# Writing out the 32-iteration loop of a cross attention, with constant waits and addresses on every engine

## The chip, the cores and the metric

The kernel runs on one core of one Trainium2 chip. The metric is the time of one execution on the device, in microseconds (us). Three runs of the kernel before took 3264.92, 3265.86 and 3261.26 us; their median is 3264.92.

## The reference

One decoder layer in float32, batch 4, 512 query tokens of width 1024. Three residual blocks follow each other, each behind a layer norm: a causal self attention with rotary embedding (32 heads of 32), a cross attention against 1601 context tokens, and a feed-forward block that picks 8 of 256 memory slots by a router. The change lies in the cross attention alone:

```python
N_HEADS, N_KV_HEADS, N_REP, HEAD_DIM = 32, 8, 4, 32
xq = q.reshape(b, s, 8, 4, 32)            # the normed x; no projection here
xk = k.reshape(b, t, 8, 32)               # keys and values are both the context, t = 1601
scores = einsum('bsgrd,btgd->bgrst', xq, xk) / sqrt(32) + mask
out = einsum('bgrst,btgd->bsgrd', softmax(scores), xv)
x = x + out.reshape(b, s, 1024)
```

So each of 4 batches has 8 groups; a group has 4 heads that share the same 1601 keys and values.

## The kernel before

The program is five stages, one after the other, each with a hand-written instruction list for every engine: `a` (norm, projections, rotary), `b` (self attention), `c` (output projection and next norm), `d` (the cross attention, the one that changes) and `e` (the feed-forward block, whose second half is written as `f`). Between stages all engines meet.

**Stage d's work.** An iteration `it` is one group of one batch, so there are 32. It has 16 score tiles, numbered `n`: 4 query blocks of 128 rows (`qt`) times 4 heads (`j`). The four tiles of one `qt` are called a unit here; there are 128 units. Per tile TensorE computes scores in two halves of 804 keys (tile `d_SC`, line 1118, two matmuls a half); VectorE adds the mask, moves the half to SBUF (`d_prob`) and keeps a running minimum (line 1283, the scores are negated); ScalarE takes the exponential over all 1608 columns with its row sum (line 1218); TensorE transposes twelve 128x128 chunks (line 1135) into three PSUM banks, four at a time; ScalarE copies the first and third group to SBUF (line 1229), VectorE the second (line 1294). The thirteenth, short chunk is done once per unit for all four heads (lines 1142 and 1235). One unit later TensorE multiplies by the values (lines 1157 and 1161, tile `d_O`), ScalarE copies `d_O` out (line 1242, once per unit), TensorE transposes that back (line 1171), VectorE sums and scales it (lines 1303 to 1311) and GpSimd adds the residual (line 1080). GpSimd also prepares the next iteration's keys (lines 1089 to 1094), and SyncE issues the loads and the store.

**What sets the order.** Nothing is planned at run time: each engine executes its list in order, and counting semaphores hold it until what it needs is done. `X.wait_ge(sem, value)` is such a wait. The next three tiles' scores are issued ahead (`AHEAD = 3`), so the order on TensorE is: half of a later tile's scores, two groups of transposes of this tile, the other half of the scores, the third group, and a part of the values.

**The loop.** Each engine runs `body(it, s)` for the 32 iterations through the helper `pairs` (line 433). It writes out iterations 0 and 1 and iterations 30 and 31 with Python integers, and puts iterations 2 to 29 into a hardware loop of 14 passes with two iterations each (`eng.Fori(1, 15)`, line 437). In the written-out iterations all semaphore values and addresses are constants. Inside the loop they depend on the loop's register: the values of the waits and the DMA addresses are worked out by register instructions of the engine's sequencer, and each pass ends with a compare-and-branch. The five loops are independent; an engine does not wait for another at its branch. Stage `b` uses the same helper.

**`apart`.** Line 427 adds one to a semaphore that nobody waits for (`passed`). Such an instruction of the sequencer stands in stage d in front of VectorE's line 1283 (twice per tile), in front of GpSimd's key preparation (once per iteration) and between SyncE's waits before it loads (once per iteration); the waits just ahead of it ride on it.

Of the kernel before, what the change touches and what calls it, by code (L numbers as in the profile page):

```python
# [420 lines left out]
def wait(eng, sem, value):  # L421

    if not isinstance(value, int) or value > 0:
        eng.wait_ge(sem, value)


def apart(eng, sem):


    eng.sem_inc(sem, 1)  # L430


def pairs(eng, body, last):

    for it in (0, 1):
        body(it, it % 2)
    with eng.Fori(1, last // 2) as i:
        for s in (0, 1):
            body(2 * i + s, s)
    for it in (last - 1, last):  # L440
        body(it, it % 2)


# [10 lines left out]
def stage_b(nc, keep, passed, early, ident_d, causal_d, qk_hi, qk_lo, v_dram, ao_hi, ao_lo):  # L454
# [29 lines left out]
    with k.ctx:  # L484
# [41 lines left out]
        def _(sp):  # L526
# [29 lines left out]
            sp.dma_start(causal[:, :], causal_d).then_inc(const_in, 16)  # L556
            load(0, 0)
            pairs(sp, body, last_it)
            store(last_it - 1, 1 - last_it % 2)
            store(last_it, last_it % 2)  # L560
# [15 lines left out]
        def _(pe):  # L576
# [61 lines left out]
            for n in range(AHEAD):  # L638
                scores(0, n, 0)
            pairs(pe, body, last_it)  # L640
            for n in range(NB):
                behind(ITS, n, ITS % 2)
# [316 lines left out]
def stage_d(nc, keep, passed, keys, mask, ident_d, ctxT, ctxV, q2_hi, q2_lo, x1, x2):  # L959
# [36 lines left out]
    def filled(use, it):  # L996

        return it * len(USES) + (1 if use == FLUSH else ORDER.index(use) + 1)

    def slot_of(use):  # L1000
        return 0 if use == FLUSH else ORDER.index(use) % 3
# [8 lines left out]
    with k.ctx:  # L1010
# [17 lines left out]
        last_it = ITS - 1  # L1028

        def turn(it, s):  # L1030

            return it // 2 if isinstance(it, int) else (it - s) // 2

        @block.sync
        def _(sp):
            def load(it, s):
                if not (isinstance(it, int) and it == 0):

                    sp.wait_ge(k_ready, it)
                    for r in range(4):  # L1040
                        sp.dma_start(kraw[32 * r:32 * r + 32, :], ctxT[bass.ds(it * D, D), :]).then_inc(kraw_in, 16)

                wait(sp, sc_done, (it - 1) * NB * 2)
                apart(sp, passed["sp"])
                wait(sp, pv_done, (it - 1) * QT)
                wait(sp, sum_ready, (it - 1) * QT)
                for r, src in enumerate((q2_hi, q2_hi, q2_lo, q2_lo)):
                    sp.dma_start(Q[32 * r:32 * r + 32, s, :, :].bitcast(F32),
                                 src[bass.ds(it * P, P), :].rearrange("(j p) t -> p j t", p=D)).then_inc(in_q[s], 16)
                sp.dma_start(V[:, s, :, :], ctxV[bass.ds(it * P, P), :, :]).then_inc(in_q[s], 16)  # L1050
                sp.dma_start(x1b[:, s, :, :], x1[bass.ds(it * S, S), :]
                             .rearrange("(q p) c -> p q c", p=P)).then_inc(in_q[s], 16)

            def store(it, s):
                sp.wait_ge(sum_ready, (it + 1) * QT)
                sp.dma_start(x2[bass.ds(it * S, S), :].rearrange("(q p) c -> p q c", p=P),
                             res[:, s, :, :]).then_inc(out_q[s], 16)

            def body(it, s):
                if not (isinstance(it, int) and it == last_it):  # L1060
                    load(it + 1, 1 - s)
                if not (isinstance(it, int) and it == 0):
                    store(it - 1, 1 - s)

            sp.dma_start(ident[:, :], ident_d).then_inc(const_in, 16)
            load(0, 0)
            pairs(sp, body, last_it)
            store(last_it, last_it % 2)
            for s in range(2):
                sp.wait_ge(out_q[s], ITS // 2 * 16)  # L1070

        @block.gpsimd
        def _(pool):
            def add(it, qt, s):
                if qt == 0:

                    wait(pool, out_q[s], turn(it, s) * 16)
                    pool.wait_ge(in_q[s], (turn(it, s) + 1) * 16 * NLOAD)
                pool.wait_ge(part_ready, it * QT + qt + 1)
                nc.gpsimd.tensor_tensor(out=res[:, s, qt, :], in0=part[:, qt % 2, :, :].rearrange("p j d -> p (j d)"),  # L1080
                                        in1=x1b[:, s, qt, :], op=ALU.add).then_inc(sum_ready, 1)

            def split_keys(it, s):

                pool.wait_ge(kraw_in, (it + 1) * 64)

                wait(pool, sc_done, (it - 1) * NB * 2)
                apart(pool, passed["pool"])
                nc.gpsimd.tensor_copy(K[:, s, :], kraw[:, :]).then_inc(kraw_hi, 1)
                pool.wait_ge(kraw_hi, 2 * it)  # L1090
                nc.gpsimd.tensor_tensor(out=K[:, s, :], in0=K[:, s, :].bitcast(F32),
                                        in1=lows[:, :].broadcast_to([P, KP]), op=ALU.mult).then_inc(kraw_hi, 1)
                pool.wait_ge(kraw_hi, 2 * it + 1)
                nc.gpsimd.tensor_tensor(out=K[:, s, :], in0=kraw[:, :], in1=K[:, s, :].bitcast(F32),
                                        op=ALU.add).then_inc(k_ready, 1)

            def body(it, s):
                if not (isinstance(it, int) and it == last_it):
                    split_keys(it + 1, 1 - s)
                for qt in range(QT):  # L1100
                    add(it, qt, s)


            pairs(pool, body, last_it)

        @block.tensor
        def _(pe):
# [98 lines left out]
            for n in range(AHEAD):  # L1206
                for half in range(2):
                    scores(0, n, 0, half)
            pairs(pe, body, last_it)
            for r in range(4):  # L1210
                values(last_it, QT - 1, last_it % 2, r)
            way_out(last_it, QT - 1, FLUSH, ITS)
# [1 line left out]
        @block.scalar  # L1214
        def _(act):
            def exponent(it, n, s):
                act.wait_ge(mx_done, (it * NB + n + 1) * 2)
                nc.scalar.activation(prob[:, n % RING, :], prob[:, n % RING, :], ACT.Exp,  # L1218
                                     bias=nmax[:, s, 1, n:n + 1], scale=-1.0,
                                     accum_out=rsum[:, s, n:n + 1]).then_inc(ex_done, 1)  # L1220

            def evac(it, n, g):
                qt, j = n // R, n % R
                use = ("full", qt, j, g)
                if j == 0 and g == 0:

                    wait(act, pv_done, it * QT + qt - 1)
                act.wait_ge(tr_done, filled(use, it))
                nc.scalar.activation(PT[:, qt % 2, 4 * g:4 * g + 4, j * P:(j + 1) * P],  # L1229
                                     T[:, slot_of(use), :].rearrange("p (c t) -> p c t", t=P),  # L1230
                                     ACT.Copy).then_inc(ev_act, 1)

            def evac_last(it, qt):
                act.wait_ge(tr_done, filled(("last", qt), it))
                nc.scalar.activation(PT[0:KLAST, qt % 2, KC - 1, :], T[0:KLAST, slot_of(("last", qt)), :],  # L1235
                                     ACT.Copy).then_inc(ev_act, 1)

            def copy_out(it, qt):
                act.wait_ge(pv_done, it * QT + qt + 1)

                wait(act, tr_done, filled(("out", qt), it))
                nc.scalar.activation(osb[:, :], O[:, :], ACT.Copy).then_inc(osb_ready, 1)

            def body(it, s):
                last = isinstance(it, int) and it == last_it
                for n in range(NB):
                    qt, j = n // R, n % R
                    if n + 1 < NB:
                        exponent(it, n + 1, s)
                    elif not last:  # L1250
                        exponent(it + 1, 0, 1 - s)
                    evac(it, n, 0)
                    if j == R - 1 and not (isinstance(it, int) and it == 0 and qt == 0):
                        copy_out(*((it, qt - 1) if qt else (it - 1, QT - 1)))
                    evac(it, n, 2)
                    if j == R - 1:
                        evac_last(it, qt)

            act.wait_ge(const_in, 16)
            exponent(0, 0, 0)  # L1260
            pairs(act, body, last_it)
            copy_out(last_it, QT - 1)

        @block.vector
        def _(dve):
            def maxima(it, n, s, half):
# [12 lines left out]
                    dve.wait_ge(mx_done, m)  # L1279
                    start = nmax[:, s, 0, n:n + 1]  # L1280
                cols = slice(half * 2 * KQ, (half + 1) * 2 * KQ)
                apart(dve, passed["dve"])
                nc.vector.tensor_tensor_reduce(  # L1283
                    out=prob[:, n % RING, cols].rearrange("p (c k) -> p c k", k=KQ), in0=SC[:, half, :, 0:KQ],
                    in1=mask[:, qt, cols].rearrange("p (c k) -> p c k", k=KQ), scale=1.0, scalar=start,
# [53 lines left out]
            for n in range(AHEAD):  # L1339
                for half in range(2):  # L1340
                    maxima(0, n, 0, half)
            pairs(dve, body, last_it)
            finish(last_it, QT - 1, last_it % 2, FLUSH, ITS)


# [687 lines left out]
```

## Time and profile before

| | |
|---|---|
| three timed runs | 3261.26 to 3265.86 us, median 3264.92 |
| profiled execution | span 3263.3 us (first to last instruction; no time around it is given) |
| TensorE | matmuls busy 3033.4 us (93%) |
| VectorE, ScalarE, GpSimd | 2375.7 us (73%), 2092.9 us (64%), 476.0 us (15%) |
| stage d, about 1276 to 3026 us | 1750 us, just over half of the span |
| granted TensorE clock, mean over the span | 0.967 |

How to read it: a stage's bound is the engine that is busy throughout it, and a share over the whole span says little, because the stages differ. Idle time on a row is the time that the engine did nothing just before that group of instructions, with what ended it; "issue" there means that the profile shows no wait that ended. Instructions marked with a q after the engine's name (PEldq, DVEq) are its sequencer's: waits, register arithmetic, branches, DMA issues. TensorE's sequencer stands under PEld.

### The profile page before, as it was taken

How to read it: one execution, taken by the hardware profiler on the slowest of the kernel's cores; microseconds unless marked ns; L12 is line 12 of the kernel's file. 1: busy time of each engine (PE TensorE's matmuls, PEld its weight loads, DVE VectorE, ACT ScalarE, POOL GpSimd, SP SyncE). 2: the span in 40 equal slices, each digit the busy share in tenths (PEclk: the TensorE clock that was granted, in tenths of full speed). 3: DMA queues.
4: the chain of work that ended last, by engine and by line, in shares of the span. 5: the costliest groups of instructions: out<-in, count | busy, mean ns of one | idle time of the engine just before them, and what ended most of it. 6: DMA issues, size and time to landing. Idle time of an engine off the chain costs nothing. (4 is left out here: it accounts for less than half of the span.)

```text
span 3263.3 us, 66181 instructions
## 1 busy us (share of the span) xinstructions
PE 3033.4 (93%) x20536; PEld 2260.4 (69%) x20536; DVE 2375.7 (73%) x5371; ACT 2092.9 (64%) x3974; POOL 476.0 (15%) x388
## 2 busy tenths in 40 slices
PE   7999999789997996999999999999999999999677
PEld 6887888566665785776776767777767677777445
DVE  6444442389998434888888888888888888888678
ACT  2111110389998102998898889888888898899222
POOL 1210220000000001121121112211111121110320
PEclk9999999899999998999999999999999999999887
DMA  5443433699998787112121212121212121210502
GB/s 178 140 133 119 129 120 94 170 217 221 219 222 230 215 253 191 33 47 53 37 62 45 55 35 64 47 53 38 61 45 55 34 65 42 58 46 14 152 0 103
DMA packets 334051, 334.06 MB, mean 102 GB/s; under 512 B 17680, under 2 KB 251856, under 8 KB 333392
## 3 DMA queue, kind: packets, MB, share of 16 engines
q1 hardware_dynamic: 333776, 330.40, 37.7%
q8 instruction: 171, 2.80, 0.4%
q14 instruction: 104, 0.85, 0.1%
HBM read 229.67 MB, written 100.66 MB: 101 GB/s over the span
## 5 line engine op out<-in xcount | busy, mean ns | idle before, releaser
L1135 PE MATMUL d_T<-d_ident,d_prob 128*128 128x128 f32 x6144 | 854.0, 276 | 0.8 <-ACT d_PT L1229 0.8
L1218 ACT ACTIVATE d_prob<-d_prob,d_nmax 128x1608 f32<-128x1608 f32 x512 | 835.9, 1633 | 18.6 <-DVE d_nmax L1283 18.6
L1135 PEld LDWEIGHTS d_T<-d_ident,d_prob 128*128 128x128 f32 x6144 | 744.8, 143 | 56.2 <-ACT d_PT L1235 3.2
L1229 ACT ACTIVATE d_PT<-d_T 128x512 f32<-128x512 f32 x1024 | 597.1, 594 | 219.3 <-PE d_T L1135 217.0
L1283 DVE CUSTOM_DVE_ANT_0 d_prob<-d_SC,cross_mask 128x804 f32<-128x804 f32 x512 | 509.7, 996 | 273.1 <-PE d_SC L1118 259.9
L1118 PE MATMUL d_SC<-cross_K,d_Q 128*128 128x402 f32 x2048 | 649.2, 398 | 59.3 <-issue 42.8
L1283 DVE CUSTOM_DVE_ANT_0 d_prob<-d_SC,cross_mask,d_nmax 128x804 f32<-128x804 f32 x512 | 535.9, 1047 | 1.6 <-PE d_SC L1118 0.8
L1118 PEld LDWEIGHTS d_SC<-cross_K,d_Q 128*128 128x128 f32 x2048 | 312.3, 192 | 305.6 <-issue 188.3
L1157 PE MATMUL d_O<-d_PT,d_V 128*32 128x512 f32 x3072 | 411.3, 608 | 0.3 <-ACT d_PT L1235 0.3
L649 ACT ACTIVATE b_prob<-b_prob,b_nmax 128x128 f32<-128x128 f32 (+3 forms) x512 | 283.6, 555 | 132.6 <-DVE b_nmax L704 132.0
L1294 DVE COPY d_PT<-d_T 128x512 f32<-128x512 f32 x512 | 351.3, 686 | 8.6 <-PE d_T L1135 8.6
L404 PE MATMUL a_M<-a_WH,a_XH 128*128 128x512 f32 x768 | 308.1, 401 | 0.4 <-DVE a_WL L289 0.4
L404 PE MATMUL a_M<-a_WL,a_XH 128*128 128x512 f32 x768 | 301.8, 393 | 0.0
L404 PE MATMUL a_M<-a_WH,a_XL 128*128 128x512 f32 x768 | 301.3, 392 | 0.0
L1080 POOL TENSOR_TENSOR d_res<-d_part,d_x 128x128 f32<-128x128 f32 x128 | 58.6, 458 | 1423.2 <-DVE d_part L1311 1423.2
L704 DVE CUSTOM_DVE_ANT_0 b_prob<-b_SC,b_causal 128x128 f32<-128x128 f32 (+3 forms) x512 | 236.5, 483 | 29.9 <-PE b_SC L586 25.6
L586 PE MATMUL b_SC<-b_K,b_Q 128*128 128x256 f32 (+2 forms) x512 | 204.6, 426 | 51.3 <-DMA b_K<-qk_lo 26.2
L595 PE MATMUL b_T<-b_ident,b_prob 128*128 128x128 f32 x1280 | 222.3, 276 | 0.2
L264 ACT ACTIVATE a_st_hi<-a_T 128x512 fp32r<-128x512 f32 x64 | 38.3, 598 | 284.2 <-PE a_T L383 284.2
L586 PEld LDWEIGHTS b_SC<-b_K,b_Q 128*128 128x128 f32 x512 | 98.1, 192 | 145.0 <-DVE b_nmax L704 120.1
L325 DVE TENSOR_TENSOR a_qcos<-a_M,a_rope 128x512 f32<-128x512 f32 x64 | 44.2, 690 | 194.5 <-PE a_M L404 194.4
L595 PEld LDWEIGHTS b_T<-b_ident,b_prob 128*128 128x128 f32 x1280 | 163.6, 142 | 11.2 <-issue 0.8
(177 smaller groups left out, 3981.5 us busy)
## 6 DMA issues: line engine op xcount, KB each, us to landing
cross_kraw<-in_ctxT SPq DMA_DIRECT2D x128, 201.0 KB, 3.8
a_wraw<-in_wqkvT SPq DMA_DIRECT2D x48, 512.0 KB, 6.1
qk_hi<-a_st_hi SPq DMA_DIRECT2D x64, 256.0 KB, 2.4
qk_lo<-a_st_lo SPq DMA_DIRECT2D x64, 256.0 KB, 2.3
b_Q<-qk_hi SPq DMA_DIRECT2D x64, 256.0 KB, 4.7
b_Q<-qk_lo SPq DMA_DIRECT2D x64, 256.0 KB, 6.1
b_K<-qk_hi SPq DMA_DIRECT2D x64, 256.0 KB, 7.9
b_K<-qk_lo SPq DMA_DIRECT2D x64, 256.0 KB, 8.4
```

The costliest lines, as they stand in the source:

```text
L404: last = nc.tensor.matmul(M[:, n % 4, :], a[:, c, t * P:(t + 1) * P], w[:, J % 2, c, :], start=c == 0 and q == 0, stop=c == CC - 1 and q == 2)
L586: nc.tensor.matmul(SC[:, SC_BANK[n], 0:cols], Q[:, s, j, qt * P:(qt + 1) * P], K[:, s, j, 0:cols], start=True, stop=True).then_inc(sc_done, 1)
L595: last = nc.tensor.transpose(T[:, T_BANK[n], c * P:(c + 1) * P], prob[:, n % RING, c * P:(c + 1) * P], ident[:, :])
L649: nc.scalar.activation(row, row, ACT.Exp, bias=nmax[:, s, n:n + 1], scale=-1.0, accum_out=rsum[:, s, n:n + 1]).then_inc(ex_done, 1)
L704: nc.vector.tensor_tensor_reduce(out=prob[:, n % RING, 0:cols], in0=SC[:, SC_BANK[n], 0:cols], in1=causal[:, S - cols:S], scale=1.0, scala ...
L1118: last = nc.tensor.matmul(SC[:, half, c, 0:KQ], Q[:, s, j, qt * P:(qt + 1) * P], K[:, s, part_ * KQ:(part_ + 1) * KQ], start=True, stop=True)
L1135: last = nc.tensor.transpose(T[:, b, c * P:(c + 1) * P], prob[:, n % RING, (4 * g + c) * P:(4 * g + c + 1) * P], ident[:, :])
L1157: nc.tensor.matmul(O[tile, :], V[:, s, 4 * r + c, :], PT[:, qt % 2, 4 * r + c, :], start=r == 0, stop=False)
L1218: nc.scalar.activation(prob[:, n % RING, :], prob[:, n % RING, :], ACT.Exp, bias=nmax[:, s, 1, n:n + 1], scale=-1.0, accum_out=rsum[:, s, ...
L1229: nc.scalar.activation(PT[:, qt % 2, 4 * g:4 * g + 4, j * P:(j + 1) * P], T[:, slot_of(use), :].rearrange("p (c t) -> p c t", t=P), ACT.Co ...
L1283: nc.vector.tensor_tensor_reduce(out=prob[:, n % RING, cols].rearrange("p (c k) -> p c k", k=KQ), in0=SC[:, half, :, 0:KQ], in1=mask[:, qt ...
L1294: nc.vector.tensor_copy(PT[:, qt % 2, 4 * g:4 * g + 4, j * P:(j + 1) * P], T[:, slot_of(use), :].rearrange("p (c t) -> p c t", t=P)).then_ ...
```

## The change

All five engines run stage d's 32 iterations written out, by a new helper; iterations 2 to 29 so get the same constants that 0, 1, 30 and 31 had. The three `apart` calls of stage d go. Stage b keeps its loop and its `apart`.

```diff
+def every(eng, body, last):
+
+    for it in range(last + 1):
+        body(it, it % 2)
...
                 wait(sp, sc_done, (it - 1) * NB * 2)
-                apart(sp, passed["sp"])
                 wait(sp, pv_done, (it - 1) * QT)
...
-            pairs(sp, body, last_it)
+            every(sp, body, last_it)
...
                 wait(pool, sc_done, (it - 1) * NB * 2)
-                apart(pool, passed["pool"])
                 nc.gpsimd.tensor_copy(K[:, s, :], kraw[:, :]).then_inc(kraw_hi, 1)
...
-            pairs(pool, body, last_it)
+            every(pool, body, last_it)
...
-            pairs(pe, body, last_it)
+            every(pe, body, last_it)
...
-            pairs(act, body, last_it)
+            every(act, body, last_it)
...
                 cols = slice(half * 2 * KQ, (half + 1) * 2 * KQ)
-                apart(dve, passed["dve"])
                 nc.vector.tensor_tensor_reduce(
...
-            pairs(dve, body, last_it)
+            every(dve, body, last_it)
```

## Rows read from the trace of the kernel before

**Rows 1.** The page's head: span, then busy us (share) and instructions by engine.
```profile
span 3263.3 us, 66181 instructions
PE 3033.4 (93%) x20536; PEld 2260.4 (69%) x20536; DVE 2375.7 (73%) x5371; ACT 2092.9 (64%) x3974; POOL 476.0 (15%) x388
```
**Rows 2.** Busy time by stretch, stage d: start:end, us, busy by engine, PEclk, DMA, GB/s.
```profile
1276.00:3026.00 1750.00, 1691.53 (x13316) 1235.40 (x13316) 1445.60 (x2945) 1510.28 (x2304) 307.07 (x221) 0.98 0.20 49
```
**Rows 3.** Waits of PE, 1410 to 3000 us: us in total, times, longest.
```profile
PE d_SC L1118 <- issue: 42.8, 13, 3.6
```
**Rows 4.** Line 437 in stage d: ns min/median/max, first to last start in us.
```profile
L437 PEldq COMPARE_BRANCH  x14: 83/3492/3950, 1499.0 to 2915.9; - x14
...
L437 ACTq COMPARE_BRANCH  x14: 40/45/45, 1499.2 to 2916.1; - x14
...
L437 DVEq COMPARE_BRANCH  x14: 55/56/72, 1500.6 to 2917.6; - x14
```
**Rows 5.** The same line on TensorE in stage b (650 to 1054 us).
```profile
L437 PEldq COMPARE_BRANCH  x14: 76/208/264, 679.7 to 1019.0; - x14
```
**Rows 6.** Line 1242, one per unit, in six stretches: first and last start.
```profile
L1242 ACT ACTIVATE d_osb<-d_O x8: 592/593/594, 1316.0 to 1406.9; 128x512 f32<-128x512 f32 x8
L1242 ACT ACTIVATE d_osb<-d_O x2: 592/592/593, 1393.7 to 1406.9; 128x512 f32<-128x512 f32 x2
L1242 ACT ACTIVATE d_osb<-d_O x8: 592/593/595, 2914.8 to 3005.7; 128x512 f32<-128x512 f32 x8
L1242 ACT ACTIVATE d_osb<-d_O x9: 592/592/595, 2836.8 to 2940.9; 128x512 f32<-128x512 f32 x9
L1242 ACT ACTIVATE d_osb<-d_O x2: 592/592/592, 1497.9 to 1516.2; 128x512 f32<-128x512 f32 x2
L1242 ACT ACTIVATE d_osb<-d_O x2: 592/592/592, 2043.6 to 2059.8; 128x512 f32<-128x512 f32 x2
```
**Rows 7.** Timeline behind the first back edge: start, us, what, idle before.
```profile
1503.05 0.64 PE L1118 MATMUL d_SC<-cross_K,d_Q 128*128 128x402 f32 x2 [3.49 <-issue]
```
**Rows 8.** Busy time by stretch inside stage d, columns as in rows 2.
```profile
1392.00:1499.00 107.00, 107.00 (x861) 78.52 (x854) 92.12 (x190) 96.89 (x149) 19.66 (x14) 1.00 0.21 50
...
1503.70:1507.10 3.40, 3.40 (x18) 2.79 (x20) 2.61 (x4) 0.86 (x2) 0.00 (x0) 0.50 0.03 7
...
2049.00:2151.00 102.00, 102.00 (x818) 74.26 (x817) 87.60 (x179) 91.30 (x140) 19.24 (x13) 1.00 0.22 53
```
**Rows 9.** Groups of instructions, 1295 to 1395 us: busy us, mean ns, idle before.
```profile
L1135 PE MATMUL d_T<-d_ident,d_prob 128*128 128x128 f32 x376 | 51.8, 274 | 0.8 <-ACT d_PT L1229 0.8
...
L1118 PE MATMUL d_SC<-cross_K,d_Q 128*128 128x402 f32 x124 | 38.7, 393 | 0.0
```
**Rows 10.** Instruction queue (packets, MB, share): 1292 to 1395, 1508 to 1611, 55 to 600 us.
```profile
q8 instruction: 7, 0.11, 0.5%
q8 instruction: 8, 0.13, 0.6%
q8 instruction: 21, 0.34, 0.3%
```
**Rows 11.** Groups of PE in stage a, 55 to 600 us, columns as in rows 9.
```profile
L404 PE MATMUL a_M<-a_WH,a_XH 128*128 128x512 f32 x727 | 290.8, 400 | 0.0
```
**Rows 12.** Timeline of a written-out iteration: VectorE frees half 1, TensorE refills it.
```profile
1386.12 0.09 DVE L1283 DVE_READ_ACCUMULATOR2_ANT d_nmax<- 128x1 f32 x1
...
1386.60 0.30 PEld L1118 LDWEIGHTS d_SC<-cross_K,d_Q 128*128 128x128 f32 x2
```
**Rows 13.** Sequencer instructions of lines 424 and 430, 1508 to 1608 us, as rows 4.
```profile
L424 PEldq ALU_OP  x106: 32/32/36, 1509.8 to 1607.4; - x106
L424 PEldq FUSED_REGOPS  x32: 42/46/60, 1508.8 to 1604.4; - x32
L430 DVEq EVENT_SEMAPHORE  x62: 21/50/712, 1508.6 to 1607.5; - x62
```
**Rows 14.** TensorE's branches in stage e's two loops, as rows 4.
```profile
L1633 PEldq COMPARE_BRANCH  x5: 76/213/241, 3087.9 to 3242.6; - x5
```

## The prediction, made before the changed kernel ran

> **What bounds the kernel now.** I read the page's head first, to see the span and which engine is busiest: TensorE, 93% of 3263.3 us [rows 1]. Then the busy time by stretch, because the change touches one stage only: stage d takes 1750 us and TensorE is busy for 1691.5 of them, ScalarE for 1510 and VectorE for 1446 [rows 2]. So the stage belongs to TensorE, and nearly all that can be won without less TensorE work is its 58 idle us and whatever its busy time is stretched by. The waits of TensorE come next, over the middle of the stage: between 1410 and 3000 us there is one single cause, 13 waits before line 1118 with 42.8 us in total, and they are put down to "issue", that is, to no semaphore [rows 3]. Thirteen is the number of times that the loop of 14 passes jumps back. Line 437, the loop's own line, confirms it: TensorE's compare-and-branch has a median of 3492 ns and up to 3950; the shortest, 83 ns, is the fourteenth, which falls through [rows 4]. The timeline behind the first one shows the matmul of line 1118 at 1503.05 after 3.49 us of idle array [rows 7].
>
> Between jumps TensorE is the bound without a break: 107.0 busy of 107 us from 1392 to 1499, ScalarE at 96.9 (91%) and VectorE at 92.1 (86%) [rows 8]. In the written-out iterations, too, its groups show 0.8 and 0.0 us of idle time in 100 us [rows 9].
>
> The kernel before contains a sample of what the change makes of the whole stage: iterations 0, 1, 30 and 31 are already written out, with constants. That is the best ruler for this change, and line 1242, which runs once per unit, is the pointer on it.
>
> **The change part by part.**
>
> *The ruler.* Eight consecutive units' copies stand at 1316.0 to 1406.9 before the loop and at 2914.8 to 3005.7 behind it [rows 6]: seven intervals, 90.9 us, twice the same. Two of the seven span an iteration's boundary and take longer, 13.2 us (1393.7 to 1406.9, [rows 6]); the others take (90.9 - 2 x 13.2) / 5 = 12.9. A pair of iterations has six ordinary units and two boundary ones, so written out it takes 6 x 12.9 + 2 x 13.2 = 103.8 us.
>
> *The loop's passes.* From the first to the last of TensorE's branches are 2915.9 - 1499.0 = 1416.9 us, 13 passes of 109.0 us [rows 4]. The fourteenth, whose branch is not taken, can be seen alone: nine copies from 2836.8 to 2940.9, 104.1 us [rows 6]. That splits the loss of a pass:
> - the jump back: 109.0 - 104.1 = 4.9 us. The unit around the first jump takes 18.3 us (1497.9 to 1516.2) in place of 13.2, 5.1 us more [rows 6]. Of this 42.8 / 13 = 3.3 us is the idle array [rows 3]. The rest is the clock: for the 3.4 us from 1503.7 the granted clock is 0.50, the lower level of 1.2 GHz, right behind the idle gap [rows 8], and half speed for 3.4 us loses 1.7. One jump confirms the split: the unit at 2043.6 to 2059.8 is only 3.0 us over [rows 6], and the clock behind it stays at 1.00 [rows 8].
> - the register arithmetic: 104.1 - 103.8 = 0.3 us per pass. TensorE's sequencer runs 106 + 32 register instructions of 32 and 46 ns in 100 us for waits alone [rows 13], about 4.9 us of its own time, and nearly all of it lies beside the array's work; 0.3 is what shows.
>
> *The sum.* 13 x (109.0 - 103.8) = 67.6 us, and 0.3 for the fourteenth pass: 68 us. ScalarE's and VectorE's branches take 45 and 56 ns [rows 4] and lie under TensorE's work; they count nothing now and nothing later.
>
> *Without the jumps.* The iterations in question then run at TensorE's full pace, and nothing else becomes late: ScalarE at 91% has some 10 us to spare in 107, VectorE 15 [rows 8], and the seven units between two jumps already run without the catch-up that a stall of TensorE gives the others.
>
> *`apart` on VectorE.* It goes 64 times per pair, 50 ns in the median [rows 13], the longest being waits. What comes instead is not in the trace: the second wait sits either on an ordinary event instruction or on line 1283's own. From above, all of it is saved on VectorE's path: 1024 x 50 ns = 51 us of VectorE time. From below, the new form holds the mask pass up by as much again, 51 us. Neither end is reached, because VectorE has room in front of TensorE. At the tightest point of a unit it frees the half at 1386.12 + 0.09 = 1386.21, and TensorE refills it at 1386.60 [rows 12], 0.39 us later and not because of it: what precedes is TensorE's own chain. I take zero, nearest to the rows that show TensorE without idle time [rows 9]. Only with that room gone would either end be paid.
>
> *`apart` on GpSimd and SyncE.* One instruction per iteration on each, bounded by the same 50 ns [rows 13]. Both engines wait for most of the stage; 0 us.
>
> *What is added: code.* TensorE now streams code for 32 iterations in place of repeating two. In the written-out stretch from 1292 to 1395 us, seven 16 KB packets of instructions arrive (0.11 MB / 7), and in a pass of the loop eight [rows 10]: the loop does not keep its code, so the traffic hardly changes. In the written-out stretch TensorE does not wait for them [rows 9]. Stage a is written out for longer, 21 packets between 55 and 600 us [rows 10], and its projections show no idle time at all [rows 11]. I take 0 us; the bounds are below.
>
> Two rules of the Trainium skill speak against this sum. "Advanced Engine Details and Errata", in its section on control flow timing, gives a compare-and-branch about 108 ns; "Runtime: NRT & Kernel Launch", section on instruction fetch mechanics, gives TensorE an instruction memory of 2048 instructions, which the loop's body, some 830 weight loads and as many matmuls, would fit. By both the 13 jumps would cost about 1.4 us, and the change would bring some 6. The measurement decides: 40 to 72 ns on ScalarE and VectorE and 208 in stage b [rows 4, 5] are of the page's size, 3492 on TensorE in stage d is not. The second page's own sentence, that a taken branch whose target is outside the fetched window forces a fetch, agrees with that.
>
> **The result.** The sum is made against the profiled execution, span 3263.3 us, 1.6 us below the median of the timed runs; I take 1.6 as what lies around it. 3264.9 - 68 = 3197 us.
>
> **The rivals.**
> 1. *The last stage's loops pay.* Its code moves to other addresses. TensorE's branches there take 213 ns in the median [rows 14]; should the three taken ones now hit the same fetch as in stage d, 3 x 3.5 = 10.5 us come back: 3207. Against it: of TensorE's three loops that the trace shows here, two never pay that fetch [rows 5, 14], so it takes more than a jump.
> 2. *The fetch stays and only changes its place.* The 3.5 us may be a code fetch that straight code needs too, once per pass; then only the register arithmetic goes (14 x 0.3 = 4 us): 3261. For it: the instruction packets are the same per pass [rows 10]. Against it: the written-out iterations run at 12.9 with the same packets.
> 3. *Slower.* The place is TensorE's instruction stream over the whole stage, some 7 packets per pair x 16 = 112. If straight code, once long enough, gets each packet late, each crossing stalls. A packet takes about 0.5% x 16 engines x 103 us / 7 = 1.2 us [rows 10]; fully exposed that is 134 us, less 68: 3331. It turns slower beyond 68 / 112 = 0.6 us per packet. Against it: rows 9 and 11, with seven and 21 packets and no such wait.
> 4. *More than the sum.* The upper end of the VectorE edit reaches the end, 51 us: 3146. Against it: the 0.39 us of room.
>
> **How the numbers follow.** Forecast 3197: 0.80. Rival 1: 0.08. Rival 2: 0.04. Rival 3: 0.04. Rival 4: 0.04. The forecast's own width is the spread of the runs, about 4 us down and 2 up, and 2 for the ruler's rounding; the range takes in rival 1 and its spread: 3190 to 3208. What a measurement of this kernel tells from no change is about 0.2%, 6.5 us. Faster: 0.80 + 0.08 + 0.04 = 0.92; within 0.2% is rival 2 (4 us): 0.04; slower is rival 3: 0.04.
>
> **What would show it.** No branch on line 437 in stage d, and no "issue" wait of 3 us before line 1118. Line 1242's intervals of 12.9 and 13.2 us from the first unit to the last, without one of 16 to 18. The granted clock at 1.00 through the whole stage. Stage d shorter by 68 us and the other stages unchanged. The prediction is wrong if new idle time of TensorE with the cause "issue" appears at regular distances (rival 3) or 13 times (rival 2), if the branches of line 1633 grow to microseconds (rival 1), or if the ordinary unit is no longer 12.9 us (rival 4 or the `apart` estimate).

## The result, and the profile after

The changed kernel takes 3187.9 us (median of 4 runs, 3184.5 to 3196.3) against 3263.7 for the kernel before beside it (3261.3 to 3265.9). The ratio is 0.9769, with a 95% interval from 0.9753 to 0.9785: 70 to 81 us less. The forecast was 3197, the range 3190 to 3208. The direction, the place and the mechanism on TensorE were right; the time came out 2 us below the low end of the range, 9 below the forecast.

The page's head after the change answers to [rows 1]:

```profile
span 3194.5 us, 60242 instructions
PE 3002.4 (94%) x20536; PEld 2249.2 (70%) x20536; DVE 2370.4 (74%) x5371; ACT 2090.0 (65%) x3974; POOL 475.7 (15%) x388
```

The counts of the computing engines' instructions are those of before; what went from the total, 5939, is sequencer work. TensorE is busy for 31 us less although it does the same work. About 20 of them are the clock, by estimate: behind 12 of the 13 jumps of the kernel before the granted clock is 0.50 for 3.4 us (the first is in [rows 8]), 41 us in all, of which half speed loses half, and after the change there is no such stretch between 1300 and 2950 us. The other 11 us are not tied to a cause. Two stretches of stage d follow, by the busy time by stretch, columns as in [rows 2]:

```profile
1276.00:2958.00 1682.00, 1661.36 (x13316) 1224.20 (x13316) 1439.99 (x2945) 1507.25 (x2304) 306.78 (x221) 0.99 0.21 51
1300.00:2950.00 1650.00, 1647.78 (x13248) 1215.33 (x13246) 1429.52 (x2925) 1501.97 (x2297) 298.73 (x217) 1.00 0.20 49
```

The same 13316 matmuls now end 68 us earlier, and in the 1650 us of the second row TensorE is idle for 2.2 us, at a granted clock of 1.00 throughout. The view of TensorE's waits, which before had the 13 waits of [rows 3], has no row left between 1410 and 2940 us.

Line 1246, the copy that was line 1242 before, is the ruler of the prediction (columns: ns min/median/max, first to last start in us). First all 128 units of the changed kernel, then the two around an iteration's boundary:

```profile
L1246 ACT ACTIVATE d_osb<-d_O x128: 592/593/597, 1319.7 to 2953.1; 128x512 f32<-128x512 f32 x128
...
L1246 ACT ACTIVATE d_osb<-d_O x2: 593/594/594, 1397.2 to 1410.3; 128x512 f32<-128x512 f32 x2
```

And all 128 of the kernel before:

```profile
L1242 ACT ACTIVATE d_osb<-d_O x128: 592/592/597, 1316.0 to 3021.3; 128x512 f32<-128x512 f32 x128
```

Before, the stage takes 3021.3 - 1316.0 = 1705.3 us on this ruler (1705.2 with one more digit), after 2953.1 - 1319.7 = 1633.4: 71.8 us less. This difference is what every experiment below is read by, since it doesn't depend on when the stage starts. After the change every ordinary unit takes 12.9 us, and a boundary takes 13.1 (1397.2 to 1410.3) in place of the 13.2 of [rows 6].

The last stage's branches, which answer to [rows 14], stayed as they were, and so did the instruction queue over 103 us of stage d, which answers to [rows 10]. First the branches of line 1636, then the queue from 1292 to 1395 us:

```profile
L1636 PEldq COMPARE_BRANCH  x5: 76/208/217, 3018.6 to 3174.8; - x5
```

```profile
q8 instruction: 7, 0.11, 0.5%
```

### The profile page after: what moved, and what is told of

It reads as the page before. It is cut to its first block and busy times, and to the rows that moved or that the text cites. A ratio compares the mean times of both kernels' runs of the same rounds, so it can differ in the third digit from the quotient of the medians.

```text
span 3194.5 us, 60242 instructions
## 1 busy us (share of the span) xinstructions
PE 3002.4 (94%) x20536; PEld 2249.2 (70%) x20536; DVE 2370.4 (74%) x5371; ACT 2090.0 (65%) x3974; POOL 475.7 (15%) x388
## 5 line engine op out<-in xcount | busy, mean ns | idle before, releaser
L1139 PE MATMUL d_T<-d_ident,d_prob 128*128 128x128 f32 x6144 | 838.1, 273 | 1.4 <-ACT d_PT L1233 0.8
L1139 PEld LDWEIGHTS d_T<-d_ident,d_prob 128*128 128x128 f32 x6144 | 733.2, 141 | 57.5 <-issue 11.9
```

The lines of the kernel that those rows point to most:

```text
L1139: last = nc.tensor.transpose(T[:, b, c * P:(c + 1) * P], prob[:, n % RING, (4 * g + c) * P:(4 * g + c + 1) * P], ident[:, :])
```

## The experiments

In the texts written before the runs, the letters of the theories are explained where they stand. "Stage d" below is the time from the first to the last of the 128 copies: 1705.2 before, 1633.4 after.

**The two kernels again, for the spread.** Neither has an edit.

> The changed kernel once more, to tell why it measured 76 us faster where 68 were forecast. Theory A, the spread between executions outside stage d: the trace shows stage d shorter by 72 us and the stages before it longer by about 4 in that one execution; then the median is 70 to 76 us below before, the spread of its runs is 5 us or more, and in a second profile stage d again takes 1667 us, while stage b (self attention) differs from 424 us. Rival B, the runs gain outside stage d for a reason that the change brings: every run lies 76 us or more below, and stages a, b, c or e are shorter than before in the new profile.

> The kernel before once more, for a second profile of it. Open: the changed kernel measures 76 us faster, while stage d alone (first to last line 1242) is 71.8 us shorter in both its profiles. Theory A (spread of the stages before d): stages a to c, which took 1285 us up to the first score of stage d in the first profile of before and 1289, 1280 in the two of the changed kernel, again lie anywhere from 1278 to 1290 here, with no tie to the change; stage d from first to last copy out takes 1700 to 1710. Rival B: stages a to c are always longer in the kernel before (1285 or more) than in the changed one, so that the change also shortens them.

The changed kernel gave 3186.0 (five runs, 3185.3 to 3188.9) against 3262.1 before (3256.9 to 3263.9), ratio 0.9773 [0.9759, 0.9786]; the kernel before, run against itself, 3264.7 (3259.8 to 3270.9). The ruler in the changed kernel's second profile, then in that of the kernel before:

```profile
L1246 ACT ACTIVATE d_osb<-d_O x128: 591/593/597, 1309.6 to 2943.1; 128x512 f32<-128x512 f32 x128
```

```profile
L1242 ACT ACTIVATE d_osb<-d_O x128: 591/593/598, 1311.8 to 3017.0; 128x512 f32<-128x512 f32 x128
```

Stage d repeats within 0.2 us (1633.5 and 1705.2), while its first copy moved by 10 us between the two profiles of the changed kernel (1319.7 and 1309.6), in stages that the change doesn't touch. So stage d can be told to a fraction of a microsecond from one profile, and the whole time can't be told to better than some 10 from one run. The stages ahead are not always longer in the kernel before, as rival B of the second text has it: its second profile has the first copy at 1311.8, between the changed kernel's two. But the five new runs of the changed kernel spread by 3.7 us, less than the 5 of theory A in the first text.

**Only TensorE written out.**

```diff
 # the kernel before, stage d
-            pairs(pe, body, last_it)
+            every(pe, body, last_it)
```

> TensorE's 32 iterations alone are written out; the other four engines keep the loop and the three apart calls. Theory A (TensorE's 13 jumps and its register arithmetic are nearly the whole gain): 64 to 72 us faster than before, the TensorE idle wait with cause issue before line 1118 is gone, the clock stays at 1.00 through stage d. Rival B (the gain comes from VectorE's and ScalarE's register instructions and apart): under 15 us faster.

It gave 3231.1 us (3227.2 to 3233.5), ratio 0.9906 [0.9891, 0.9921]: 31 us, less than half, short of the 64 to 72 of theory A and above the 15 that rival B allows. My theory that the stall was TensorE's alone fell here. The ruler takes 1677.4 us:

```profile
L1248 ACT ACTIVATE d_osb<-d_O x128: 590/592/598, 1311.9 to 2989.3; 128x512 f32<-128x512 f32 x128
```

The waits of VectorE and of TensorE between 1410 and 2980 us in this kernel (us in total, times, longest):

```profile
DVE d_prob L1289 <- issue: 39.8, 13, 3.3
...
PE d_SC L1124 <- DVE d_nmax L1289: 27.1, 13, 2.3
```

VectorE now shows what TensorE showed before, 13 waits put down to no semaphore, and TensorE waits 13 times for VectorE. The timeline of the first one (start, us, what, idle before and its cause):

```profile
1499.44 1.00 DVE L1289 CUSTOM_DVE_ANT_0 d_prob<-d_SC,cross_mask 128x804 f32<-128x804 f32 x1 [3.08 <-issue]
...
1500.49 0.63 PE L1124 MATMUL d_SC<-cross_K,d_Q 128*128 128x402 f32 x2 [2.10 <-DVE d_nmax L1289]
```

And the loop's line around it, on ScalarE and on VectorE:

```profile
L437 ACTq COMPARE_BRANCH  x1: 45/45/45, 1494.7 to 1494.7; - x1
...
L437 ACTq FUSED_REGOPS  x1: 78/78/78, 1495.0 to 1495.0; - x1
...
L437 DVEq COMPARE_BRANCH  x1: 56/56/56, 1496.2 to 1496.2; - x1
...
L437 DVEq FUSED_REGOPS  x1: 111/111/111, 1499.0 to 1499.0; - x1
```

VectorE's branch itself is recorded with 56 ns, but its next instruction starts 2.8 us after it; on ScalarE that gap is 0.3. So VectorE's record shows the branch and not what follows it, while TensorE's stall stands inside its branch's own duration [rows 4]. The trace of before had this already. The same line there, around the first jump:

```profile
L437 PEldq COMPARE_BRANCH  x1: 3783/3783/3783, 1499.0 to 1499.0; - x1
...
L437 DVEq COMPARE_BRANCH  x1: 56/56/56, 1500.6 to 1500.6; - x1
...
L437 PEldq FUSED_REGOPS  x1: 88/88/88, 1502.9 to 1502.9; - x1
...
L437 DVEq FUSED_REGOPS  x1: 111/111/111, 1503.5 to 1503.5; - x1
```

TensorE was away from 1499.0 to 1502.9, VectorE from 1500.6 to 1503.5: two stalls, one mostly over the other.

**All but TensorE written out.** `apart` is gone here too, as in the changed kernel.

```diff
 # the changed kernel, stage d
-            every(pe, body, last_it)
+            pairs(pe, body, last_it)
```

> The reverse: all engines but TensorE are written out and apart is gone; TensorE keeps its loop. Theory A: 13 idle waits of about 3.3 us on TensorE stay, the time is within 6 us of before (3257 to 3265). Rival B: 50 us or more faster.

It gave 3240.1 (3237.8 to 3244.0), ratio 0.9935 [0.992, 0.995]: 22 us, where I had expected at most 6. TensorE's waits stay, as the view from 1410 to 3000 us shows; the ruler stands below it:

```profile
PE d_SC L1122 <- issue: 40.1, 13, 3.4
```

```profile
L1246 ACT ACTIVATE d_osb<-d_O x128: 592/593/597, 1309.0 to 3001.2; 128x512 f32<-128x512 f32 x128
```

The stage takes 1692.2 us, which is 13 less than before. The remaining 9 of the 22 us lie outside stage d or in the spread; that difference stays open.

Per jump the rulers add up like this, each measured from the kernel that has the same `apart` and no jumps: VectorE's stall without TensorE's costs (1677.4 - 1636.4) / 13 = 3.2 us (1636.4 is the next experiment's), TensorE's without VectorE's (1692.2 - 1633.4) / 13 = 4.5, and both together (1705.2 - 1636.4) / 13 = 5.3, not 7.7. What they share, 2.4 us, comes back only when both go. These prices hold the register arithmetic and what the clock costs, the latter not in equal parts: behind VectorE's stall alone it fell at 4 of the 13 jumps, behind TensorE's alone at 9, behind both at 12. The jumps at which it did not fall show the stalls by themselves, by how much longer the unit around the jump is than another boundary unit of the same kernel: 2.4 to 2.5 us for VectorE's (nine jumps), 2.9 to 3.3 for TensorE's (four), and 3.0 for both (one jump in each of two profiles). With both there, VectorE's stall is hidden whole.

**The changed kernel with `apart` kept.**

```diff
 # the changed kernel, stage d
                 wait(sp, sc_done, (it - 1) * NB * 2)
+                apart(sp, passed["sp"])
...
                 wait(pool, sc_done, (it - 1) * NB * 2)
+                apart(pool, passed["pool"])
...
                 cols = slice(half * 2 * KQ, (half + 1) * 2 * KQ)
+                apart(dve, passed["dve"])
```

> All engines written out, but the three apart calls of stage d stay. Theory A: apart on VectorE is hidden except at an iteration's boundary, where a unit took 13.2 us with it and 13.1 without; so 31 x 0.1 = about 3 us slower than the changed kernel, ordinary units unchanged at 12.9. Rival B: apart is worth nothing (13.1 stays, the boundary got shorter by the constants): the same time as the changed kernel. Rival C: it is worth 50 ns on each of 1024 halves, some 50 us slower.

It gave 3191.6 (3190.3 to 3197.2), ratio 0.9793 [0.978, 0.9807], and these rulers:

```profile
L1248 ACT ACTIVATE d_osb<-d_O x128: 592/593/598, 1311.2 to 2947.5; 128x512 f32<-128x512 f32 x128
...
L1248 ACT ACTIVATE d_osb<-d_O x2: 592/592/592, 1388.8 to 1402.0; 128x512 f32<-128x512 f32 x2
```

Stage d takes 1636.4, which is 2.9 us more than with `apart` gone, as theory A had it, and the boundary is back at 13.2 us: 31 boundaries of 0.1 us. The next experiment keeps `apart` on SyncE and GpSimd and has 1633.5, so the 2.9 are VectorE's. Ordinary units take 12.9 either way. The timeline at the boundary shows where. First with `apart` kept, then the changed kernel:

```profile
1389.78 0.60 PE L1177 MATMUL d_T<-d_ident,d_osb 128*128 128x128 f32 x4
...
1390.54 0.69 DVE L1309 TENSOR_REDUCE d_red<-d_T 128x128 f32<-128x512 f32 x1
...
1390.77 1.17 PE L1141 MATMUL d_T<-d_ident,d_prob 128*128 128x128 f32 x8
```

```profile
1398.21 0.60 PE L1175 MATMUL d_T<-d_ident,d_osb 128*128 128x128 f32 x4
...
1398.85 0.69 DVE L1306 TENSOR_REDUCE d_red<-d_T 128x128 f32<-128x512 f32 x1
...
1399.20 1.07 PE L1139 MATMUL d_T<-d_ident,d_prob 128*128 128x128 f32 x8
```

VectorE's sum over the transposed output starts 0.76 us after the back-transposes with `apart`, 0.64 without, and the next eight transposes take 1.17 against 1.07 us. That some of them wait in between for the bank that the sum reads is argued here; the last experiment tests it. An iteration has 56 uses of three banks and starts again at bank 0, and 56 is not a multiple of three; so behind a boundary a bank is asked for again after two uses instead of three. The kernel before had the row for it, in its waits between 1410 and 3000 us:

```profile
PEld d_T L1135 <- DVE d_red L1303: 2.6, 14, 0.2
```

**TensorE and VectorE written out, the others looping.** SyncE and GpSimd keep `apart`, VectorE not.

```diff
 # the changed kernel, stage d, with apart back on sp and pool
-            every(sp, body, last_it)
+            pairs(sp, body, last_it)
...
-            every(pool, body, last_it)
+            pairs(pool, body, last_it)
...
-            every(act, body, last_it)
+            pairs(act, body, last_it)
```

> TensorE and VectorE are written out, ScalarE, GpSimd and SyncE keep their loops. With TensorE alone written out the gain was 31 us, and VectorE stood for 3.1 us behind each of its own 13 jumps. Theory A (two stalls that covered each other, TensorE's 3.5 and VectorE's 2.8 us, and no third): 70 to 78 us faster than before, within 4 us of the changed kernel, stage d 1633 to 1637 us from first to last copy out; ScalarE's sequencer is back 0.26 us after its jump. Rival B (a third stall comes up behind these, on ScalarE or SyncE): 13 units of 14 us or more stay, and the gain is under 60 us.

It gave 3191.4 (3188.5 to 3195.2), ratio 0.9774 [0.9759, 0.9789]. The ruler, then ScalarE's end of the loop:

```profile
L1248 ACT ACTIVATE d_osb<-d_O x128: 592/593/597, 1314.0 to 2947.5; 128x512 f32<-128x512 f32 x128
```

```profile
L437 ACTq COMPARE_BRANCH  x14: 40/45/45, 1496.4 to 2842.5; - x14
...
L437 ACTq FUSED_REGOPS  x13: 68/68/78, 1496.6 to 2739.2; - x13
```

Stage d takes 1633.5, the changed kernel's time. ScalarE's next instruction starts 0.2 to 0.3 us behind the first branch. There is no third stall: writing out ScalarE, GpSimd and SyncE brought nothing that can be seen.

**Four iterations in a pass.** All engines loop, seven passes and six jumps.

```diff
 # the kernel before; stage d calls this on all five engines with k = 4
+def many(eng, body, last, k):
+
+    for it in (0, 1):
+        body(it, it % 2)
+    with eng.Fori(0, (last - 3) // k) as i:
+        for m in range(k):
+            body(k * i + (m + 2), m % 2)
+    for it in (last - 1, last):
+        body(it, it % 2)
```

> The kernel before with four iterations in a pass of stage d's loop on every engine: 7 passes, 6 jumps, apart and the register arithmetic as before. Theory A (the price is per jump): 7 of 13 jumps go, 7 x 4.9 = 34 us faster than before; six units of 16 to 18 us stay. Rival B (the price is that of fetching the body again, so it grows with the body): the six jumps cost twice as much each, and the time is within 8 us of before. Rival C (the price is the register arithmetic): no gain.

It gave 3229.3 (3221.3 to 3231.1), ratio 0.9885 [0.9869, 0.99]: 34 us, about half the gain for half the jumps, as theory A had it. The units around the six jumps that are left take 16.3 to 19.7 us. The ruler takes 1668.6, 36.6 less than before for seven jumps:

```profile
L1253 ACT ACTIVATE d_osb<-d_O x128: 592/593/597, 1316.5 to 2985.1; 128x512 f32<-128x512 f32 x128
```

The loop's line at the first jump, on TensorE and ScalarE:

```profile
L448 PEldq COMPARE_BRANCH  x1: 3823/3823/3823, 1603.5 to 1603.5; - x1
...
L448 ACTq COMPARE_BRANCH  x1: 45/45/45, 1603.6 to 1603.6; - x1
...
L448 ACTq FUSED_REGOPS  x1: 83/83/83, 1606.2 to 1606.2; - x1
```

A pass twice as long hardly makes TensorE's jump dearer (3.8 us here, as at the first jump before; the table below has the medians), but ScalarE, whose jump was free, now stands for 2.6 us as well.

**Stage b's loop on TensorE, made longer.** Two kernels: four iterations per pass, and all 14 pairs' iterations in two passes with a single jump.

```diff
 # the changed kernel, stage b; k = 4 in one kernel, 14 in the other
-            pairs(pe, body, last_it)
+            many(pe, body, last_it, k)
```

> As the run with fourteen iterations a pass, with four: a pass of some 920 instructions of TensorE, six jumps. With some 460 the jump took 0.27 us, with 1830 in stage d 3.5, with 3200 8.7. Theory A (there is a size that the engine keeps): 0.3 us again if 920 lie below it, else 3 us or more. Rival B (the price grows in step with the body): about 1.5 to 2 us.

> The changed kernel, with TensorE's loop in stage b (self attention) at 14 iterations a pass in place of two, so one jump in place of 13. There a pass of two iterations has some 460 instructions of TensorE and its jump took 0.27 us; fourteen have some 3200. Theory A (a jump is dear when the body is longer than what the engine keeps of its code): the one jump takes 3 to 4 us. Rival B (stage d's jumps are dear for another reason of that stage): it takes 0.3 us.

The loop's line on TensorE, with four iterations and then with 14:

```profile
L454 PEldq COMPARE_BRANCH  x7: 83/215/247, 704.5 to 1014.5; - x7
```

```profile
L454 PEldq COMPARE_BRANCH  x2: 83/4354/8625, 835.1 to 1028.7; - x2
```

With four, the branches are as short as in [rows 5]; with 14, the one that is taken takes 8625 ns (the other, 83 ns, falls through), where theory A had 3 to 4 us. The price doesn't grow with the pass, it jumps in. Instructions between two branches, counted in the traces (a few records can be missing), and the time from a taken branch to the engine's next sequencer instruction (medians):

| engine, loop | instructions | us |
|---|---|---|
| TensorE, stage b | 461 | 0.27 |
| TensorE, stage b, 4 iterations | 916 | 0.27 |
| TensorE, stage d | 1837 | 3.6 |
| TensorE, stage d, 4 iterations | 3669 | 3.7 |
| TensorE, stage b, 14 iterations | 3187 | 8.7 |
| VectorE, stage b | 170 | 0.31 |
| VectorE, stage d | 403 | 2.8 |
| VectorE, stage d, 4 iterations | 804 | 2.9 |
| ScalarE, stage d | 268 | 0.26 |
| ScalarE, stage d, 4 iterations | 534 | 2.6 |

The limit lies between 916 and 1837 instructions on TensorE, between 170 and 403 on VectorE and between 268 and 534 on ScalarE. ScalarE's rows are of one stage. TensorE's free passes are of stage b, which has a dear one too; VectorE's free pass is of stage b and its dear ones are of stage d, so that there the stage itself is not ruled out.

What a dear jump waits for stands in the queues that bring instructions. From 700 to 1000 us, inside stage b's loop, the kernel with four iterations a pass gets none of them: the list of its DMA queues (packets, MB, share of the 16 engines' time) has one line, that of the loads and stores.

```profile
q1 hardware_dynamic: 45878, 66.77, 92.6%
```

The changed kernel and the one before get none there either. In stage d of the kernel before, the list around the first jump, 1499 to 1503 us, is this:

```profile
q8 instruction: 1, 0.02, 2.0%
q14 instruction: 1, 0.01, 0.6%
```

All 13 jumps there are alike: one packet on q8 starts 0.9 to 1.6 us after TensorE's branch, one on q14 1.0 to 1.3 us after VectorE's. Where TensorE alone loops, the one on q14 is missing. So the code of a short pass is still there at the jump, and that of a long one is fetched again while the engine stands. The traces also show why one jump took 8.7 us and not 3.6. The one taken branch with 14 iterations starts at 835.1; up to 841 us there is no instruction packet, and from 841 to 842 the first:

```profile
q1 hardware_dynamic: 762, 1.39, 107.6%
```

```profile
q1 hardware_dynamic: 119, 0.22, 101.7%
q8 instruction: 1, 0.02, 8.1%
```

It starts 5.9 us after the branch in place of about 1.0, which is nearly the whole difference. Until then the stage's loads keep the DMA engines full (107.6% by their packets' times, over 835 to 841 us); that these hold the packet up is likely, but was not tried. Each kernel ran once: 3186.7 us with four, 3199.3 with 14.

**Stage b written out as well.**

```diff
 # the changed kernel, stage b, on all five engines
-            pairs(pe, body, last_it)
+            every(pe, body, last_it)
```

> The changed kernel with stage b (self attention) written out on every engine as well; apart stays in that stage. Its 13 jumps took 0.27 us on TensorE, 0.31 on VectorE and 0.25 on ScalarE and none stood for code. Theory A (only jumps behind a long body are dear): within 5 us of the changed kernel, since 13 x 0.3 = 4 us is the most that the jumps can give. Rival B (a loop is dear by itself): 20 us or more faster.

It gave 3192.4 (3191.6 to 3197.7), ratio 0.9797 [0.9783, 0.981], no better than the changed kernel and 6 us above its second set of runs, where theory A had at most 5. Stage b by stretch, in this kernel and then in the changed one's second profile:

```profile
620.00:1064.00 444.00, 387.73 (x2944) 260.76 (x2944) 395.52 (x1382) 402.00 (x1352) 20.04 (x33) 0.97 0.92 227
```

```profile
620.00:1059.00 439.00, 389.64 (x2944) 263.68 (x2944) 399.08 (x1383) 399.01 (x1352) 20.03 (x33) 0.97 0.93 229
```

TensorE is busy for the same time, 388 and 390 us. The 5 us between the stretches tell nothing: from its first to its last matmul the stage takes 431.4 us here, and 425.6 and 431.7 in the two profiles of the changed kernel. That the 13 jumps, 0.3 us each, give something back can't be seen in this scatter.

**The banks in turn through all iterations.** Written-out iterations are constants, so the place of a use can be counted over the whole stage, and a bank is asked for again after three uses at the boundary too.

```diff
 # the changed kernel, stage d
-    def slot_of(use):
-        return 0 if use == FLUSH else ORDER.index(use) % 3
+    def place(use, it):
+        return ITS * len(ORDER) if use == FLUSH else it * len(ORDER) + ORDER.index(use)
+
+    def slot_of(use, it):
+        return place(use, it) % 3
...
+        at = place(use, it) - 3
+        return ORDER[at % len(ORDER)], at // len(ORDER)
```

> The changed kernel, with the three PSUM banks for the transposes taken in turn over all 32 iterations; so far each iteration starts again at bank 0, 56 uses after the last start, so that its first two groups wait for the banks of the two uses just before them. With written-out iterations every bank is a constant, and the turn can run through. Theory A (the unit at an iteration's boundary takes 13.1 in place of 12.9 us for this, and apart moved it from 13.2 by letting VectorE's line 1306 end earlier): boundary units fall to 12.9, 31 x 0.22 = 7 us faster than the changed kernel. Rival B (the boundary is dear for the next iteration's keys or loads): 13.1 stays, same time.

It gave 3181.9 (3178.3 to 3184.0), ratio 0.9757 [0.9743, 0.977]. The rulers:

```profile
L1246 ACT ACTIVATE d_osb<-d_O x128: 592/594/598, 1306.5 to 2933.5; 128x512 f32<-128x512 f32 x128
...
L1246 ACT ACTIVATE d_osb<-d_O x2: 593/594/595, 1383.8 to 1396.7; 128x512 f32<-128x512 f32 x2
```

The boundary is an ordinary unit now, 12.9 us, and stage d takes 1627.1: 6.4 less than the changed kernel, 31 boundaries of 0.2. This shows the bank as the boundary's price (31 x 0.22 = 7 was expected), and it is the fastest of the kernels run here. In the whole time its gain over the changed kernel is about the size of the spread, and the two intervals overlap; the ruler is what separates them.

## Why the prediction was right and where it failed

- **Removing the jumps and the register arithmetic: right in size.** The step's 68 us (67.6 and 0.3) measured 1705.2 - 1636.4 = 68.9, with `apart` kept. The ruler held over the whole stage: 103.8 us per pair was forecast, and 103.5 came out with `apart` gone (ScalarE's 13 passes with only TensorE and VectorE written out: 2842.5 - 1496.4 = 1346.1 us).
- **"`apart` on VectorE ... I take zero": this is the term that was mis-sized.** It measured 2.9 us on the ruler (3191.6 - 3186.0 = 5.6 between medians of two kernels). The 0.39 us of room [rows 12] was read inside a unit, and there it held: ordinary units didn't change. But I had called it the tightest point of a unit and took it for the stage; at the iteration's boundary VectorE's sum is on TensorE's path, and each 0.1 us that VectorE loses there is paid 31 times. Rival 4's mechanism was true, at 3 us and not at 51. With the 71.8 us that the stage gave in all, the forecast would have been 3264.9 - 71.8 = 3193, still in its range; so this term is not the whole miss.
- **"The forecast's own width is the spread of the runs, about 4 us down and 2 up": this is what put the low end wrong.** Three runs of one kernel lay within 5 us. But the stages ahead of stage d scatter by more: the first copy of the ruler stands anywhere from 1306.5 to 1319.7 us in the profiles shown here, in kernels with the same code there. The profiled execution of the changed kernel was its slowest run, 3196.3, 1 us from the forecast; its others were 3184 to 3189. With 10 down, the range would have reached 3187. Taken together, 68.9 + 2.9 = 71.8 us are shown in stage d, inside the measured 70 to 81. So of the 9 us between the forecast and the measured time 4 are these steps (71.8 in place of 68), 1 is the base (3264.9, the median of three runs, is 3263.7 with the fourth), and 4 are not tied to any step; they are within that scatter, and that they are nothing else is not shown.
- **"ScalarE's and VectorE's branches ... count nothing now and nothing later": wrong for VectorE, though the sum was not touched.** VectorE stood for 2.8 us behind each of its 13 jumps. I read the branch's duration and not the gap behind it. Since the change wrote all engines out, both stalls went together; with TensorE's alone, only 31 us of the 76 would have come.
- **Jump and clock: the split holds.** The prediction had one jump without the lower clock, 3.0 us over a boundary unit. The second profile of the kernel before has another, 3.0 again; the other 24 jumps of the two profiles, each with 3.4 us or so at 0.50, are 4.7 to 5.3 over. With no idle gap after the change, the granted clock stays at 1.00 from 1300 to 2950 us.
- **The rivals.** The last stage's loops didn't pay (208 ns, as in [rows 14]). The fetch didn't change its place, and straight code didn't stall: the instruction queue still brings 7 packets in 103 us, and TensorE's wait list from 1410 to 2940 us is empty.
- **The two rules of the Trainium skill that the prediction weighs.** By "Advanced Engine Details and Errata", section on control flow timing, and "Runtime: NRT & Kernel Launch", section on instruction fetch mechanics, of the Trainium skill, the change would have brought some 6 us; 76 came. The second one's sentence on a taken branch that forces a fetch agrees with the traces, one packet at each dear jump and none at stage b's. Its 2048 instructions for TensorE are more than a pass may have here: one of 1837 already paid.

## What to carry to other kernels

A loop's back edge can cost microseconds on several engines at once, and the one you see covers the others: look on every engine at the gap from the branch to its next instruction, not only at the branch, and remove it on all of them: here TensorE alone gave 31 of 76 us. Below some length of the pass the jump is nearly free, and the queues that bring instructions show which loops pay; writing out one that doesn't, stage b's, gave nothing that could be seen. And when the loop is gone, its seams can go as well: whatever restarted in each iteration, such as a rotation of buffers, can run on through all of them.

## What the runs showed of the hardware that was not expected

- The price of a taken branch is a step, not a slope: 0.27 us for 461 and 916 instructions on TensorE, 3.6 for 1837 and 3.7 for 3669; on VectorE 0.31 for 170, 2.8 for 403 and 2.9 for 804.
- A loop with a short pass gets no instruction packet for 300 us; each jump of a long one in stage d has one that starts about 1 us after the branch.
- It can be dearer: 8.7 us for one jump in stage b, where the DMA engines are full and the packet starts 5.9 us after the branch.
- VectorE and ScalarE record such a branch with 45 to 72 ns and stand for 2.5 to 3.1 us from it to their next instruction; TensorE has the time in the branch's record.
- Code that runs straight on didn't make TensorE wait: it was idle for 2.2 us in 1650.
